# First attention: the two large expert weights are loaded from ACT's queue at units five and six, in place of SP's queue at the last units

**Profile.** One profiled execution on the slowest core, in us unless ns is written; L12 is line 12 of the kernel. 1 busy time (PEld: TensorE's weight loads), 2 busy tenths in 40 slices (PEclk: granted clock), 3 DMA queues, 4 the chain that ended last, 5 costly groups with the idle time before them and its releaser, 6 DMA issues.

```text
span 2005.2 us, 31961 instructions
## 1 busy us (share of the span) xinstructions
PE 1801.9 (90%) x10672; PEld 1012.1 (50%) x10673; DVE 1121.3 (56%) x2299; ACT 755.6 (38%) x1469; POOL 555.1 (28%) x954
## 2 busy tenths in 40 slices
PE   7799999999969999676999969888987999988888
PEld 4344444443346665354666636566553444455654
DVE  6688888887242221765222255733465888746334
ACT  3277777777421111112112111222132676752220
POOL 2322222222111111452111140266133222223650
PEclk9699999999689999778999989899996999998999
DMA  3311111113310000301000050122414122002223
GB/s 107 87 36 42 42 42 42 40 37 144 117 52 26 21 24 19 97 1 50 23 21 24 21 176 10 61 87 87 123 52 86 23 42 40 3 18 70 90 76 124
DMA packets 82074, 114.36 MB, mean 57 GB/s; under 512 B 17273, under 2 KB 61465, under 8 KB 81177
## 3 DMA queue, kind: packets, MB, share of 16 engines
q1 hardware_dynamic: 70808, 82.23, 14.4%
q0 software_dynamic: 11136, 30.42, 4.8%
HBM read 78.35 MB, written 33.69 MB: 56 GB/s over the span
## 4 chain that ended last, share of the span: by engine, by line
PE 70%; DVE 16%; issue 4%; DMA 3%; another core or an unknown queue 2%; POOL 1%; ACT 1%; SPq 0%; POOLq 0%; DVEq 0%; ACTq 0%
PE psum L1542 13%; PE psum L1064 9%; PE psum L1048 7%; DVE region_a L812 7%; PE psum L1563 7%; PE psum L1009 6%; PE psum L1781 4%; PE psum L1752 3%; PE psum L1763 2%; PE psum L1800 2%; PE psum L1552 2%; PE psum L1801 1%; PE psum L938 1%; PE psum L1033 1%
## 5 line engine op out<-in xcount | busy, mean ns | idle before, releaser
L812 DVE TENSOR_REDUCE region_a<-psum 128x1 f32<-128x640 f32 (+7 forms) x576 | 528.4, 954 | 109.1 <-PE psum L1014 57.6
L916 ACT ACTIVATE region_w<-psum 128x512 f32<-128x512 f32 x864 | 465.6, 600 | 222.7 <-PE psum L1048 219.3
L1542 PE MATMUL psum<-region_w,region_a 128*128 x608 | 271.2, 599 | 1.5 <-DVE region_a L1623 1.2
L1064 PE MATMUL psum<-region_w,region_a 128*32 128x512 f32 (+3 forms) x2304 | 253.8, 514 | 1.0 <-POOL region_w L739 0.6
L739 POOL TENSOR_SCALAR_AFFINE_SELECT region_w<-region_w 128x512 f32<-128x512 f32 x192 | 122.3, 637 | 458.7 <-ACT region_w L916 454.6
L1009 PE MATMUL psum<-region_a,y_norm 48*128 48x512 bf16 (+7 forms) x816 | 224.1, 351 | 4.9 <-DVE region_a L812 3.8
L1048 PE MATMUL psum<-y_norm,region_a 51*128 51x512 bf16 (+1 forms) x612 | 205.4, 399 | 7.0 <-DMA y_norm<-region_a 5.2
L1542 PEld LDWEIGHTS psum<-region_w,region_a 128*128 128x128 f32 x608 | 114.0, 193 | 132.2 <-issue 132.2
L1630 DVE TENSOR_TENSOR region_a<-psum,region_a 128x512 f32<-128x512 f32 x76 | 52.6, 692 | 215.1 <-PE psum L1542 215.1
L1430 POOL DMA_INDIRECT region_a<-token_rows,region_a x116 | 113.1, 975 | 147.5 <-DVE region_a L1406 86.8
L1563 PE MATMUL psum<-region_w,region_a 128*128 x608 | 137.7, 379 | 1.9 <-ACT region_a L1602 1.9
(11 more groups left out here) (220 smaller groups left out, 2692.7 us busy)
## 6 DMA issues: line engine op xcount, KB each, us to landing
y_norm<-a_q SPq DMA_DIRECT2D x132, 64.0 KB
token_rows<-y_norm SPq DMA_DIRECT2D x16, 512.0 KB, 5.2
y_norm<-answer_rows SPq DMA_DIRECT2D x16, 512.0 KB, 6.1
y_norm<-b_q SPq DMA_DIRECT2D x36, 128.0 KB
region_w<-in_f_wg SPq DMA_DIRECT2D x1, 4096.0 KB, 13.4
region_w<-in_f_wu SPq DMA_DIRECT2D x1, 4096.0 KB, 13.4
region_w<-in_f_wd SPq DMA_DIRECT2D x1, 4096.0 KB, 14.8
region_w<-answer_rows SPq DMA_DIRECT2D x8, 512.0 KB, 8.6
```

Source lines behind the costliest of these rows:

```text
L812: dve.tensor_reduce(dst, src, AX_X, ALU.max, negate=True).then_inc(self.ring_done.sem, 1)
L916: act.activation(self.p[col % P_RING][:, :, i % 4, :], c.bank[ST_BANKS[s % 3]].rearrange("p (h t) -> p h t", h=GQ), ACT.Exp, scale=self.sc ...
L1064: mm = pe.matmul(c.bank[ACC_BANK][32 * h:32 * h + 32, P * lo:512], self.vp[slot][:, j, :], self.p[col % P_RING][:, h, lo:4, :], start=(j = ...
L1542: mm = pe.matmul(bank[:, :], self.yt[:, f, :], w[:, f, bass.ds(own * self.hidden + 512 * half, 512)], start=(f == 0), stop=(f == FT - 1))
```

**Timings so far.**

| what | before |
|---|---|
| time, median of 3 | 2004.8 us |
| profiled execution: its time / its span | 2006.96 / 2005.2 us |
| PE, DVE, ACT, POOL busy, share of the span | 90%, 56%, 38%, 28% |
| 450 to 500 us: PE busy, granted clock, DMA | 46.30 us, 0.97, 136 GB/s |
| 500 to 550 us: PE busy, granted clock, DMA | 45.40 us, 0.69, 129 GB/s |
| 300 to 350 us (first attention, middle): PE busy, granted clock, DMA | 47.88 us, 1.00, 41 GB/s |
| 1760 to 1770 us (second attention, last unit): PE busy, granted clock, DMA | 9.46 us, 1.00, 0 GB/s |
| issue of the first weight, of the second, of the third | 464.34, 493.95, 534.67 us |
| time to landing of a weight of 4 MB | 13.4, 13.4, 14.8 us |

**Computes.**

```python
# layer 1: attention
scores = einsum('bkgtd,bksd->bkgts', qg, k) / sqrt(hd)
attn = softmax(where(causal, scores, -inf))
ctx = einsum('bkgts,bksd->bkgtd', attn, v)
x = x + (ctx @ Wo + b_out)
# layer 2: one expert of four for each token
g = einsum('td,edf->tef', x, Wg)        # Wg, Wu: 4 x 256 x 1024 f32, 4 MB each
u = einsum('td,edf->tef', x, Wu)
y = einsum('tef,efd->ted', silu(g) * u, Wd)
out = take_along_axis(y, top_idx)[:, 0] * top_w
```

**Change tried.** SP's list of side loads keeps only a small fill with zeros. The loads of the gate and up weights are handed to ACT's program as a new list: at the start of unit 4 (the fifth) ACT issues the gate weight, at the start of unit 5 the up weight, each whole, on its own queue. The third load stays as it is. The second attention gets an empty list.

```diff
-    def __init__(self, c, name, ln, hd, w, wo, tables, bias, bias_out, mask_q, identb, side_loads, late_loads):
+    def __init__(self, c, name, ln, hd, w, wo, tables, bias, bias_out, mask_q, identb, side_loads, late_loads, act_loads):
...
-        self.side_loads, self.late_loads = side_loads, late_loads
+        self.side_loads, self.late_loads, self.act_loads = side_loads, late_loads, act_loads
...
         def unit(u, slot, left):
             first = isinstance(u, int) and u == 0
+            if 4 <= u < 4 + len(self.act_loads):
+                self.act_loads[u - 4](act)
             for s, (i, j, col) in enumerate(STEPS):
...
-        def attention(name, hd, w, wo, tables, bias, bias_out, side_loads=(), late_loads=()):
+        def attention(name, hd, w, wo, tables, bias, bias_out, side_loads=(), late_loads=(), act_loads=()):
...
-                          t["mask_q"], t["identb"], side_loads, late_loads)
+                          t["mask_q"], t["identb"], side_loads, late_loads, act_loads)
...
-            attention("a0", 8, "a0_w", "a0_wo", "a0", "a0_bias", "a0_bo", [start.zero_rows] + w0.loads()[0:2], w0.loads()[2:3])
+            attention("a0", 8, "a0_w", "a0_wo", "a0", "a0_bias", "a0_bo", [start.zero_rows], w0.loads()[2:3], w0.loads()[0:2])
```

**Estimate beforehand.** TensorE was taken to bound the first attention, at 26.6 us a unit. The terms summed as 2004.8 - 16.5 + 1.6 + 1 = 1990.9 us, predicted as 1991 us with a range of 1985 to 1998.

**Effect.** Run time stayed within half a per cent, down by 0.24%.

The kernel takes 2001.62 us after the change (median of 16 runs, 1994.62 to 2005.63) against 2005.94 us before (16 runs, 2002.1 to 2009.42). The ratio is 0.9976 with a 95% interval of 0.9965 to 0.9986: 4.3 us faster, between 2.8 and 7.0. The traced execution after took 1994.62 us, with a span of 1992.9 us; it is the fastest of its 16 runs.

A forecast was written before the change was run, and what follows sets the result against it.

The forecast's parts named there:

- What the change removes: First attention's end: rows no longer wait behind the weights, 13.5 us less in the last unit plus 3.0 in another.
- What it gives back at the projection: Second attention's projection: it begins on a fallen clock, 16 transposes in 3.58 us against 1.97, about 1.6 us more.
- What it adds at the fifth and sixth unit: First attention, fifth and sixth unit: rows delayed by weights on another queue, plus ACT's two issues, 1 us more.
- The rival: Both units with weights: rows wait across queues, clock falls some 30 us each, ending at 2024 us; slower given 0.03.

**Why the prediction was wrong.**

The change moves two loads of 4 MB from SP's queue in the last units of the first attention to ACT's queue at its fifth and sixth unit. A unit is one batch and one group of four query heads; there are 16, one behind the other, and each needs a 12 KB row of score maxima for each of its halves, which SP brings. 1991 us was predicted, 1985 to 1998; 2001.62 was measured.

**What the change removes: right.** The prediction took 3.0 us from the unit with the first weight and 13.5 us from the last, 16.5 in all, by the second attention as a control. In the trace after, the stretch from the rows of the fourteenth unit to the projection that ends the attention is 82.35 us against 99.73 before: 17.4 us less, and the last unit runs at full clock.

**What it gives back at the projection: wrong and small.** 1.6 us were set aside for a clock that falls at the end of a unit without weights, as in the second attention. The first 16 transposes of the projection take 1.97 us before and after; nothing was given back.

**What it adds at the fifth and sixth unit: the step that failed.** The prediction put 1 us on delayed rows and ACT's issues, as the weights travel on another queue. The two units cost 9.9 us (29.41 + 33.77 against 2 x 26.63), and in two further traces 9.5 and 10.3. The cause is the same wait that the change takes from the last units: the 12 KB row of maxima for the second half of a unit lands 7.96 and 8.54 us after its issue, behind a weight of 4 MB that ACT issued 3.9 us ahead of it and that keeps the DMA engines full (a share of 0.91 from 205 to 210 us). PE stands still for 2.8 to 3.5 us in each, and the clock falls to 1.2 GHz for some 3 to 10 us behind one of the waits or both.

That this is the cause is shown from two sides. With the same two weights in eight pieces of 1 MB, one at the start of each of eight units on ACT's queue, every unit took 26.6 us, the clock stayed at full, and the kernel took 1988.63 us, 17.2 us below the kernel before run beside it (2005.86), which is what the end of the attention gains. With the whole weights issued from ACT at about their old place, a row took 7.44 and 7.49 us, the last unit ran at half clock, and the kernel took 2015.85 us. So the gain belongs to the place, the loss to a whole burst that is still under way when a row is issued, and another queue alone does not protect the row. With each whole weight issued at a later step of the same units, when the row had landed, the kernel took 1993.83 us: one unit then waited for the next row instead, which stood on SP's queue behind operands that the weight had held up.

The Trainium skill, DMA: Bandwidth & Descriptors, section "Queues, rings and completion order", says that SP's and ACT's queues have rings on the same 16 engines, and that an engine goes from one ring to the next only between packets. The traces fit the sharing: the row on SP's queue took 7.96 us behind a load on ACT's. Where the packets end, no run here shows.

**The rival was half right.** It was written down that the rows would wait across queues too and the clock fall in both full units, for 17 us a unit and 2024 us. The wait came; its price was 2.8 to 7.1 us a unit, as the clock, where it fell, was back at full after 3 to 10 us and not 30. The prediction argued against this rival from the 3.0 us that the unit with the first weight lost at the old place. That was the price of one such wait, read from the trace before, and the sum should have carried it twice, 6 us, where it had 1.

**What stays open.** With 17.4 us gained and 9.9 lost, 7.5 us are left. Within the attention the three traces give 7.1 to 7.9 us (from the pair of rows of the third unit to the projection, 384.7 to 385.5 us against 392.57), where the medians give 4.3 with an interval up to 7.0. The difference lies outside of these units: in the stretch before them (140.6 to 141.7 us after, 144.1 before, but 145.8 and 143.0 with the weights at their old place on ACT's queue and with the pieces, where nothing in this stretch differs) and in the layers behind, whose totals differ by 6 us among three traces of one kernel. Which of them makes the median smaller than the trace's gain was not settled. Whole weights at the fifth and sixth unit on SP's own queue were not run, so what the queue alone does at the new place is not known.

**What to carry to other kernels.**

A large load on a second queue still stands in the way of a small transfer that the critical engine waits for; what protects the small one is a burst that is through, or nearly so, when it is issued. Cut the load into pieces that fit between two such transfers (here 1 MB, of which each landed in about 5 us), and spread them over units. Look also at what stands ahead of the small transfer on its own queue, as the load may hold that up: with whole weights issued after one row, the next row still took 5.63 us. When a wait is moved rather than removed, price it at the new place by what it cost at the old one.

**What the runs showed of the hardware.**

The clock's answer to a wait of one length is not fixed: with PE held for 2.7 and 2.8 us in two units of one execution, it stayed at 1.00 after the first and fell to 0.50 after the second. How long it stays down differs too. In units that still had scores of a next unit to compute it was back at 1.00 after some 3 to 17 us. In the last unit, which has none, it stayed at 0.50 for about 30 us in the kernel before and again with the weights at their old place on ACT's queue, with PE counted as busy nearly throughout. What decides this was not tried.
